# Two of sixteen edge chunks fetched by TensorE instead of GpSimd in hops 1 to 4 of a graph attention kernel

## The chip, the cores and the metric

One core of one Trainium2 chip. The metric is device time in microseconds (us), the median of repeated runs; smaller is better.

## The reference

A graph of 3125 nodes with 128 features each (eight heads of sixteen) and 100,000 edges, sorted by destination. Two layers with residuals, all in fp32: an attention layer that diffuses over five hops, then three graph convolutions.

```python
h  = relu(layernorm(x))
# layer 0
hn = layer_norm(h, ln1_g, ln1_b)
fh, ft, fe = hn @ W_head.T, hn @ W_tail.T, hn @ W_ent.T        # each (3125, 8, 16)
e  = einsum('ehd,xhd->eh', leaky_relu(fh[src] * ft[dst], 0.2), attn)
e  = e * log(deg)[dst][:, None] / 16
a  = softmax of e over the edges of each dst
f  = fe
for _ in range(5):
    msg = f[src] * a[:, :, None]
    f   = 0.85 * segment_sum(msg, dst, n) + 0.15 * fe
rst = f + h
x  = x + feed_forward(layer_norm(rst, ln2_g, ln2_b)) + rst
# layer 1
norm = dinv[src] * edge_weight * dinv[dst]                     # with self loops
g  = relu(layernorm(x))
three times: g = segment_sum((g @ W)[src] * norm, dst, n) + b  # relu between
out = x + g
```

The hops, `f[src]` above all, are what the change touches.

## The kernel before

**Tiles.** The nodes lie in 25 buckets (`NB`) of 125 (`BN`), a node a partition. The sorted edges are cut at bucket bounds into items of at most 128 edges, an edge a partition: 806 of them, padded to 816. A turn handles sixteen items (`PER_ITER`) in four groups (`SLOTS`) of four (`G`); there are 51 turns (`ITERS`), and the last ten of them have fifteen real items (`FULL_ITERS` is 41).

**Stages.** Setup and sorting; the projection to fh, ft and fe (matmuls at L969, copied from PSUM by ScalarE at L770); a pass of bf16 one-hots that counts degrees (L1418); the score pass, in which GpSimd gathers rows `fh|fe` of each edge's source from `tab_he` (L670), TensorE makes the tail rows by one-hots (L1008), VectorE multiplies (L1445) and reduces them to scores (L1434), and SyncE (SP) stores the gathered fe rows as `edge_fe` (L545); the softmax by scans; hop 0, which loads `edge_fe` back by plain DMA; hops 1 to 4; the feed-forward; the three convolutions, which multiply by a dense adjacency matrix `adj` kept in DRAM (adds at L1664).

**A hop (1 to 4).** The sums of the hop before lie in PSUM banks 0 to 6. VectorE adds them to 0.15 fe into `na`, one instruction for each bank (L1599); SP and ScalarE store `na` to DRAM as `tab_f` (L573, L842); TensorE clears the banks (L879). Then, group by group:
- ScalarE (`stage_pass`, L733 to L740) copies four columns of source indices to `stage`, once the group's slot is free (`groups_done`).
- GpSimd (`gather_pass`, L660 to L673) waits for the stage and issues one indirect DMA for each item, 128 rows of 512 bytes into `ga`. There are four slots.
- VectorE (`message_groups`, L1222) multiplies the gathered rows by the attention shares (`weigh`, L1213), and makes the next group's destination one-hots `hot` (`onehots`, L1164).
- TensorE (`sum_groups`, L886) multiplies hot by ga, four items a group, into the bucket's columns of PSUM (L906); in hop 1 also hot by the edge weights into one column (L903).

**The adjacency, beside the hops.** In the first 44 turns (`BUILD_ITERS`) of each of the four hops two "steps" of `adj` are built. For a step, VectorE makes a one-hot `hot_p` (L1183) and four weighted one-hots `prod` (L1187) in `build_factors`; TensorE multiplies them into four cells of PSUM bank 7 (L895, the cell products); VectorE takes the cells up, one after the other (L1198, `build_sums`), which frees the bank (`acc_ready`); SP stores them.

**What sets the order.** It is written out by hand: each engine runs its own program, and semaphores hold them together. In message_groups, the factors of step u are made ahead, in the odd group before it (k odd), and the sums are taken in the even group (k even):

```python
weigh(r, k)
...onehots of the next group...
if r0 < BUILD_ITERS and k % 2 == 0:
    build_sums(s, r, k // 2)
elif r0 < BUILD_ITERS and (k < SLOTS - 1 or r1 < BUILD_ITERS):
    dve.wait_ge(got_second[k_], led_at(s, r_))
    build_factors(s, r_, k_ // 2)
```

GpSimd's queue in the hops holds nothing but gathers, ScalarE's only the staging.

## Time and profile before

| | |
|---|---|
| median of 3 runs | 6490.11 us (6485.56 to 6499.33) |
| the profiled execution, its span | 6489.3 us |
| score pass | 143 to 1316 us |
| hop 0 | 1494 to 1821 us |
| hops 1 to 4 | 1821 to 5917 us |
| convolutions | 6030 to 6489 us |
| TensorE (PE) busy | 4021.0 us, 62% |
| GpSimd (POOL) busy | 3899.4 us, 60% |
| VectorE (DVE) busy | 3634.5 us, 56% |
| ScalarE (ACT) busy | 410.7 us, 6% |

The profile is one execution, read from the start of its span. PE are matmuls, PEld the loads of their weights, which overlap them. A row of a timeline gives start, duration, engine, line, operation, output and inputs by the program's names (U and gap are arenas that hold many of the tiles named above; ps is PSUM), and in brackets how long the engine had been idle and what ended that. "issue" is idle time in which the engine waited for nothing that the profile shows. PEclk is the granted clock of TensorE: 1.00 is 2.4 GHz, 0.50 is 1.2 GHz. A matmul in fp32 stands there as several records.

### The profile page before, as it was taken

How to read it: one execution, taken by the hardware profiler on the slowest of the kernel's cores; microseconds unless marked ns; L12 is line 12 of the kernel's file. 1: busy time of each engine (PE TensorE's matmuls, PEld its weight loads, DVE VectorE, ACT ScalarE, POOL GpSimd, SP SyncE). 2: the span in 40 equal slices, each digit the busy share in tenths (PEclk: the TensorE clock that was granted, in tenths of full speed). 3: DMA queues.
4: the chain of work that ended last, by engine and by line, in shares of the span. 5: the costliest groups of instructions: out<-in, count | busy, mean ns of one | idle time of the engine just before them, and what ended most of it. 6: DMA issues, size and time to landing. Idle time of an engine off the chain costs nothing.

```text
span 6489.3 us, 89996 instructions
## 1 busy us (share of the span) xinstructions
PE 4021.0 (62%) x19868; PEld 3618.8 (56%) x19869; DVE 3634.5 (56%) x7020; ACT 410.7 (6%) x1409; POOL 3899.4 (60%) x4074
## 2 busy tenths in 40 slices
PE   3655544615779989865555545555545555555899
PEld 1444544515678888855544535444544444543899
DVE  7765656688865555545555535555535555544211
ACT  0111111110000000000000000000000000001000
POOL 1577766701057777767777767777776777773000
PEclk9655555558965555555555555565555555556999
DMA  3355566504633333223333323332222233332576
GB/s 75 101 144 156 146 159 138 157 15 147 179 97 78 78 79 79 72 68 78 78 79 79 78 62 79 78 80 78 78 62 78 78 80 78 78 71 83 215 272 231
DMA packets 527258, 671.90 MB, mean 104 GB/s; under 512 B 102531, under 2 KB 411212, under 8 KB 516717
## 3 DMA queue, kind: packets, MB, share of 16 engines
q0 software_dynamic: 143008, 320.73, 19.1%
q1 hardware_dynamic: 373160, 337.55, 17.0%
q10 hardware_dynamic: 11044, 13.10, 0.9%
q8 instruction: 18, 0.29, 0.0%
q14 instruction: 28, 0.22, 0.0%
HBM read 511.17 MB, written 161.03 MB: 104 GB/s over the span
## 4 chain that ended last, share of the span: by engine, by line
POOL 27%; PE 23%; issue 21%; DMA 14%; DVE 11%; ACT 2%; DVEq 1%; POOLq 0%; ACTq 0%; SPq 0%; PEldq 0%; PEld 0%
POOL U L670 27%; DMA U<-tab_f,stage 9%; PE ps L906 7%; PE ps L1120 7%; PE ps L895 5%; DMA U<-edge_fe 2%; DVE gap L1187 2%; PE ps L1008 2%; DMA U<-tab_he,stage 1%; DVE U L1213 1%; DVE U L1556 1%; DVE U L1528 1%; ACT stage L733 1%; DVE ex_it L1434 1%; DVEq L1187 1%
## 5 line engine op out<-in xcount | busy, mean ns | idle before, releaser
L670 POOL DMA_INDIRECT U<-tab_f,stage x3224 | 3054.3, 947 | 1325.6 <-issue 863.6
L906 PE MATMUL ps<-U 128*125 128x128 f32 x8160 | 2006.7, 400 | 1040.4 <-DVE U L1213 1038.5
L906 PEld LDWEIGHTS ps<-U 128*125 128x125 f32 x8160 | 1667.2, 289 | 1174.9 <-issue 1174.9
L1213 DVE TENSOR_TENSOR U<-U,ex_it 128x512 f32<-128x512 f32 x1020 | 715.6, 702 | 1021.1 <-DMA U<-tab_f,stage 1018.8
L1164 DVE TENSOR_TENSOR U<-dloc,iota_p 128x500 f32<-128x500 f32 x1225 | 839.1, 685 | 531.5 <-DMA U<-tab_f,stage 482.2
L670 POOL DMA_INDIRECT U<-tab_he,stage x806 | 792.5, 983 | 444.3 <-issue 237.7
L895 PE MATMUL ps<-gap 128*128 128x125 f32 x2816 | 723.8, 436 | 459.0 <-DVE gap L1187 458.2
L895 PEld LDWEIGHTS ps<-gap 128*128 128x128 f32 x2816 | 627.1, 328 | 545.4 <-DVE gap L1187 543.1
L1008 PE MATMUL ps<-U 125*128 x1632 | 422.4, 440 | 445.4 <-ACT U L786 445.4
L1008 PEld LDWEIGHTS ps<-U 125*128 125x128 f32 x1632 | 363.3, 327 | 504.9 <-issue 504.9
L1198 DVE SCALAR_TENSOR_TENSOR gap<-gap,U,ps 128x125 f32<-128x125 f32 x1408 | 485.2, 345 | 153.3 <-DVE gap L1198 41.2
L903 PEld LDWEIGHTS ps<-w_it,U 128*125 128x125 f32 x1632 | 439.0, 329 | 152.9 <-issue 152.5
L733 ACT COPY stage<-src_it 128x4 int32 (+1 forms) x1023 | 197.3, 193 | 5143.1 <-PE ps L906 3841.7
L903 PE MATMUL ps<-w_it,U 128*125 x1632 | 361.6, 291 | 119.5 <-DVE U L1213 119.4
L1187 DVE TENSOR_SCALAR gap<-iota_p,U,raw 128x125 f32<-128x125 f32 x1408 | 403.1, 349 | 0.0
L1445 DVE TENSOR_TENSOR U<-U,ps 128x512 f32<-128x512 f32 x204 | 140.7, 690 | 404.6 <-DMA U<-tab_he,stage 255.1
L1183 DVE TENSOR_TENSOR gap<-U,iota_p 128x512 f32<-128x512 f32 x352 | 243.6, 692 | 209.4 <-DMA U<-tab_f,stage 209.4
L1001 PE MATMUL ps<-ident,U 128*125 128x128 f32 x816 | 217.4, 422 | 40.1 <-DVE U L1164 40.1
L1653 DVE TENSOR_TENSOR U<-ps,gap 128x125 f32<-128x125 f32 x75 | 21.6, 289 | 380.6 <-PE ps L1120 380.6
L1001 PEld LDWEIGHTS ps<-ident,U 128*125 128x125 f32 x816 | 197.8, 333 | 42.0 <-DVE U L1164 41.7
L1120 PE MATMUL ps<-ex_it,U 125*128 125x125 f32 x1500 | 171.5, 274 | 2.2 <-DVE ex_it L1647 2.2
L1120 PE MATMUL ps<-U 125*128 125x125 f32 x1500 | 172.4, 273 | 0.0
(243 smaller groups left out, 2105.9 us busy)
## 6 DMA issues: line engine op xcount, KB each, us to landing
adj<-gap SPq DMA_DIRECT2D x1408, 64.0 KB
edge_fe<-U SPq DMA_DIRECT2D x204, 256.0 KB, 2.5
U<-edge_fe SPq DMA_DIRECT2D x204, 256.0 KB, 3.0
U<-tab_f,stage POOLq DMA_INDIRECT x3224, 2.5
ex_it<-adj SPq DMA_DIRECT2D x30, 1600.0 KB, 6.2
U<-adj SPq DMA_DIRECT2D x30, 1600.0 KB, 6.2
fe_a<-adj SPq DMA_DIRECT2D x15, 1600.0 KB, 6.1
U<-tab_he,stage POOLq DMA_INDIRECT x806, 2.9
```

The costliest lines, as they stand in the source:

```text
L670: pool.indirect_dma_start(to[:, k, j, :], None, table, bass.IndirectOffsetOnAxis(ap=stage[:, k, j:j + 1], axis=0)).then_inc(landed[k], 16)
L733: nc.scalar.copy(stage[:, to, :], src_it[:, bass.ds(item_of(r, k, ahead), G)]).then_inc(staged, 1)
L895: mm = nc.tensor.matmul(ps[:, 7 * BANK + j * CELL:7 * BANK + (j + 1) * CELL], hot_p[:, u, j, :], prod[:, u, j, :], start=True, stop=True)
L903: nc.tensor.matmul(ps[0:BN, bass.ds(b + W_SUMS, 1)], hot[:, k, j, :], w_it[:, bass.ds(r * PER_ITER + (k * G + j), 1)], start=False, stop=F ...
L906: mm = nc.tensor.matmul(ps[0:BN, bass.ds(b * F, F)], hot[:, k, j, :], ga[:, k, j, :], start=False, stop=False, skip_group_check=True)
L1001: t = nc.tensor.transpose(bank(k % 2)[0:BN, j * P:(j + 1) * P], hot[:, k, j, :], ident[:])
L1008: mm = nc.tensor.matmul(bank(2 + k % 2)[:, j * F:(j + 1) * F], hot_t[:, k % 2, j, :], nb_pad[0:BN, bass.ds(b, 1), :].rearrange("p b f -> p ...
L1120: mm = nc.tensor.matmul(bank(u, BN).rearrange("p (w d) -> p w d", d=WN), rows_[0:BN, b, :], cells[:, :, b, :], start=(b == 0), stop=(b == ...
L1164: return v.tensor_tensor(to[:, (k + ahead) % SLOTS], dloc[:, bass.ds(item_of(r, k, ahead), G)].unsqueeze(2).to_broadcast([P, G, BN]), iota ...
L1187: ins = v.tensor_scalar(prod[:, u, j, :], iota_bn, win_b[:, bass.ds(i, 1)], win_w[:, bass.ds(i, 1)], ALU.is_equal, ALU.mult)
L1198: ins = v.scalar_tensor_tensor(out=win_acc[:, u, j, 0:CELL], in0=before, scalar=win_same[:, bass.ds(win_item(s, r, u, j), 1)], in1=ps[:, 7 ...
L1213: v.tensor_tensor(rows_, rows_, by, ALU.mult).then_inc(msgs_ready, 1)
```

## The change

In hops 1 to 4 the last two items of each turn's sixteen are no longer gathered by GpSimd. For each of them a one-hot of the source nodes (125 nodes x 25 buckets x 128 edges, bf16, 819 KB) is made once, in the score pass, by VectorE (`make_picks`), and stored to DRAM by SP. In each hop ScalarE's queue loads the two picks of a turn back. The node table is split into three bf16 parts, high, mid and low (`split_table`: ScalarE copies, VectorE subtracts), and TensorE multiplies one-hot by parts, 25 matmuls of 384 columns, into bank 7 (`gather_rows`); VectorE adds the three parts up and weighs the row (`weigh_gathered`). Both fetches come in even groups. In the building turns `build_factors` moves from the odd group ahead to the even group, behind `weigh_gathered`, and the cell products and `build_sums` move to the odd group, since they use the same bank. The reload of `x` moves behind the last hop, because the low parts lie in its tile. Cut to its core:

```diff
+ON_PE = 2
+PE_CHUNK = CHUNKS - ON_PE
+SPLIT = 3
+KEY_BASE = 0x3000
...
+        picks = sb("picks", [P, ON_PE, NB, P], BF16)
+        src_row = sb("src_row", [P, ON_PE, P], BF16)
+        node_key = sb("node_key", [P, NB, REP], BF16)
...
+            sp.wait_ge(src_keys, 1)
+            for n in range(steps):
+                sp.dma_start(item_src_d.rearrange("(k n) c e -> n c k e", n=steps)[n],
+                             src_key[n * CHUNKS + PE_CHUNK:(n + 1) * CHUNKS]).then_inc(srcs_out, 16)
...
                         sp.dma_start(edge_fe[:, bass.ds(item_of(r, k), G), :],
                                      ga_wide[:, k, :, F:2 * F]).then_inc(stored[k], 16)
+                        if k % 2:
+                            t = k // 2
+                            sp.wait_ge(picks_made[t], r + 1)
+                            sp.dma_start(picks_d[bass.ds(r, 1), t].rearrange("o p n -> (o p) n"),
+                                         picks[:, t].rearrange("p b e -> p (b e)")).then_inc(picks_out[t], 16)
+                            load_src_row(r + 1, t)
...
-                        for j in range(G - (k == SLOTS - 1 and r0 >= FULL_ITERS)):
+                        if table is tab_he:
+                            here = G - (k == SLOTS - 1 and r0 >= FULL_ITERS)
+                        else:
+                            here = G - (k == SLOTS - 1) * ON_PE
+                        for j in range(here):
...
                         act.wait_ge(groups_done, r * SLOTS + (s * GROUPS + k + 1))
                         stage_group(r, k)
+                        if k % 2 == 0:
+                            t = k // 2
+                            act.dma_start(picks[:, t].rearrange("p b e -> p (b e)"),
+                                          picks_d[bass.ds(r, 1), t].rearrange("o p n -> (o p) n")
+                                          ).then_inc(picks_in[t], 16)
+
+            def split_table(n):
+
+                for k in range(BANKS):
+                    b0, b1 = bank_buckets(k)
+                    act.wait_ge(sums_out, n * BANKS + k + 1)
+                    nc.scalar.copy(split_of(b0, b1)[0:BN, :, 0, :], na[0:BN, b0:b1]).then_inc(high_ready, 1)
+                for k in range(BANKS):
+                    b0, b1 = bank_buckets(k)
+                    act.wait_ge(rest_ready, n * BANKS + k + 1)
+                    nc.scalar.copy(split_of(b0, b1)[0:BN, :, 1, :], rest_of(k)).then_inc(mid_ready, 1)
...
             act.wait_ge(exp_out, -(-CI // BPB))
-            for p0, p1 in ((0, EVEN), (EVEN, BN)):
-                act.dma_start(x_sb[p0:p1], nodes_of(a["x"])[p0:p1]).then_inc(x_again, 16)
...
                 act.dma_start(rows_of(tab_f)[:, b0:b1], na[:, b0:b1]).then_inc(table_out, 16)
+                split_table(s - 1)
+                for t in range(ON_PE):
+                    act.wait_ge(picks_out[t], 16 * (ITERS + 1))
                 stage_pass(s)
...
+            act.wait_ge(groups_done, SLOTS + HOPS * GROUPS)
+            for p0, p1 in ((0, EVEN), (EVEN, BN)):
+                act.dma_start(x_sb[p0:p1], nodes_of(a["x"])[p0:p1]).then_inc(x_again, 16)
...
+            def gather_rows(s, r, t, building):
+                if building:
+                    pe.wait_ge(acc_ready, r * BSLOTS + (steps_before(s) + t + 1))
+                else:
+                    pe.wait_ge(rows_used, r * ON_PE + (picked_before(s) * ON_PE + t))
+                pe.wait_ge(picks_in[t], r * 16 + 16 * (picked_before(s) + 1))
+                for b in range(NB):
+                    mm = nc.tensor.matmul(bank(7, SPLIT * F), picks[0:BN, t, b, :],
+                                          split_of(b, b + 1)[0:BN].rearrange("p b n f -> p (b n f)"),
+                                          start=(b == 0), stop=(b == NB - 1))
+                mm.then_inc(rows_gathered, 1)
             def sum_groups(s, r0, r1, building):
+                if s and r0 == 0:
+                    pe.wait_ge(split_ready, s * BANKS)
+                if s and not building:
+                    pe.wait_ge(acc_ready, steps_before(s + 1) + 1)
                 with pe.Fori(r0, r1) as r:
                     for k in range(SLOTS):
-                        if building and k % 2 == 0:
+                        if s and k % 2 == 0:
+                            gather_rows(s, r, k // 2, building)
+                        if building and k % 2:
                             u = k // 2
                             pe.wait_ge(prod_ready, r * BSLOTS + (steps_before(s) + u + 1))
 
-                            pe.wait_ge(acc_ready, r * BSLOTS + (steps_before(s) + u + 1))
+                            pe.wait_ge(rows_used, r * ON_PE + (picked_before(s) * ON_PE + u + 1))
...
+            def weigh_gathered(s, r, t):
+                dve.wait_ge(rows_gathered, r * ON_PE + (picked_before(s) * ON_PE + t + 1))
+                row = ga[:, SLOTS - 1, G - ON_PE + t]
+                v.tensor_reduce(row, bank(7, SPLIT * F).rearrange("p (n f) -> p f n", n=SPLIT), AX.X,
+                                ALU.add).then_inc(rows_used, 1)
+                dve.wait_ge(rows_used, r * ON_PE + (picked_before(s) * ON_PE + t + 1))
+                row = row.rearrange("p (h d) -> p h d", h=HEADS)
+                v.tensor_tensor(row, row, by, ALU.mult)
...
             def message_groups(s, r0, r1):
...
+                        if k < SLOTS - 1:
+                            dve.wait_ge(got[k], got_at(s, r, k, r0))
+                            weigh(r, k).then_inc(msgs_ready, 1)
+                        else:
+                            weigh(r, k, G - ON_PE).then_inc(msgs_ready, 1)
...
-                        if r0 < BUILD_ITERS and k % 2 == 0:
+                        if k % 2 == 0:
+                            weigh_gathered(s, r, k // 2)
+                        if r0 < BUILD_ITERS and k % 2:
                             build_sums(s, r, k // 2)
-                        elif r0 < BUILD_ITERS and (k < SLOTS - 1 or r1 < BUILD_ITERS):
-
-                            dve.wait_ge(got_second[k_], led_at(s, r_))
-                            build_factors(s, r_, k_ // 2)
+                        elif r0 < BUILD_ITERS:
+
+                            if k == 0:
+                                dve.wait_ge(got_second[k_], led_at(s, r_))
+                            build_factors(s, r, k // 2)
+            def split_table(n):
+
+                def rests(k):
+                    b0, b1 = bank_buckets(k)
+                    dve.wait_ge(high_ready, n * BANKS + k + 1)
...
+                    v.tensor_tensor(rest_of(k), na[0:BN, b0:b1], split_of(b0, b1)[0:BN, :, 0, :],
+                                    ALU.subtract).then_inc(rest_ready, 1)
+
+                def lows(k):
+                    b0, b1 = bank_buckets(k)
+                    dve.wait_ge(mid_ready, n * BANKS + k + 1)
+                    v.tensor_tensor(split_of(b0, b1)[0:BN, :, 2, :], rest_of(k), split_of(b0, b1)[0:BN, :, 1, :],
+                                    ALU.subtract).then_inc(split_ready, 1)
+
+                for k in range(BANKS + 2):
+                    if k < BANKS:
+                        rests(k)
+                    if k >= 2:
+                        lows(k - 2)
...
+                    link(v.tensor_scalar(row_b.bitcast(I32), row_i[0], float(KEY_BASE), None, ALU.add))
+                    link(v.tensor_copy(src_key, row_b.bitcast(BF16)[:, :, 0:2 * P:2]))
...
+            def make_picks(r, t):
+                dve.wait_ge(src_row_in[t], r * 16 + 16)
+                dve.wait_ge(picks_out[t], r * 16 + 16)
+                by = [P, NB, P // REP, REP]
+                v.tensor_tensor(picks[:, t].rearrange("p b (m q) -> p b m q", q=REP),
+                                src_row[:, t].rearrange("p (m q) -> p m q", q=REP).unsqueeze(1).to_broadcast(by),
+                                node_key[:].unsqueeze(2).to_broadcast(by), ALU.is_equal).then_inc(picks_made[t], 1)
...
             def score_groups(r0, r1):
                         onehots(hot, r, k, 1).then_inc(msgs_ready, 1)
+                        if k % 2 == 0:
+                            make_picks(r, k // 2)
```

**TensorE, the start of a hop's building turns, before.** L895 are the cell products, L906 the sums of a group (its first of four; ISA rows carry waits, TENSOR_LOAD reads bucket numbers).

```order
L895 MATMUL ps<-gap 128x125 [waits acc_ready,prod_ready]
L895 MATMUL ps<-gap 128x125 x3
...
L460 TENSOR_LOAD bucket_row
...
L906 ISA [waits msgs_ready]
L906 MATMUL ps<-U 125x128
```

The cell products stand ahead of the even group's sums and wait for the factors and the bank. The same place after the change, where L982 is the fetch, L1002 the cell products, L1013 the sums:

```order
L980 ISA [waits acc_ready]
L982 MATMUL ps<-U,picks 128x384 [waits picks_in0]
L982 MATMUL ps<-U,picks 128x384 x15
L982 MATMUL ps<-split_high,picks 128x384 x9
...
L1013 ISA [waits msgs_ready]
L1013 MATMUL ps<-U 125x128
...
L1000 REGISTER_ALU [waits prod_ready]
L1002 MATMUL ps<-gap 128x125 [waits rows_used]
L1002 MATMUL ps<-gap 128x125 x3
...
L982 MATMUL ps<-U,picks 128x384 [waits picks_in1,acc_ready]
```

The fetch now stands ahead of the even group's sums and waits for the bank and the pick; the cell products stand ahead of the odd group's sums and wait for `rows_used`, which VectorE's reduce of the fetch raises.

**VectorE, an even group and the odd group behind it, before.** L1213 is weigh, L1164 onehots, L1198 build_sums, L1183 and L1187 build_factors.

```order
L1164 ISA [waits got_first3,groups_done]
L1164 TENSOR_TENSOR U<-dloc,iota_p 128x500
L1198 ISA [waits acc_out1,cell_sums]
L1198 SCALAR_TENSOR_TENSOR gap<-gap,U,ps 128x125
...
L1213 ISA [waits got3]
L1213 TENSOR_TENSOR U<-U,ex_it 128x512
...
L1164 ISA [waits got_first0]
...
L1183 ISA [waits got_second0]
L1183 TENSOR_TENSOR gap<-U,iota_p 128x512
L1187 ISA
L1187 TENSOR_SCALAR gap<-iota_p,U,raw 128x125
```

The same engine after the change, from the even group's one-hots to the odd group's sums; L1271 is onehots, L1327 and L1331 weigh_gathered, L1289 the first of build_factors, L1319 weigh, L1304 build_sums:

```order
L1271 ISA [waits got_first1,groups_done]
L1271 TENSOR_TENSOR U<-dloc,iota_p 128x500
...
L1327 TENSOR_REDUCE U<-ps 128x128 [waits rows_gathered]
L1331 ISA [waits rows_used]
L1331 TENSOR_TENSOR U<-U,ex_it 128x128
L1289 ISA [waits got_second1]
L1289 TENSOR_TENSOR gap<-U,iota_p 128x512
...
L1319 TENSOR_TENSOR U<-U,ex_it 128x512
...
L1301 ISA [waits cell_sums]
L1304 ISA [waits acc_out0]
L1304 SCALAR_TENSOR_TENSOR gap<-gap,U,ps 128x125
```

The factors, which followed the odd group's weighing, now stand behind `weigh_gathered` and so behind the wait for the fetch; the sums stand in the odd group.

## Rows read from the trace of the kernel before

**Rows 1.** The page's part 1, busy time by engine.
```profile
PE 4021.0 (62%) x19868; PEld 3618.8 (56%) x19869; DVE 3634.5 (56%) x7020; ACT 410.7 (6%) x1409; POOL 3899.4 (60%) x4074
```

**Rows 2.** Who waited for whom, GpSimd, 1829 to 5912 (us in total, times, longest us).
```profile
POOL U L670 <- issue: 863.6, 2833, 0.4
```

**Rows 3.** Timeline of GpSimd in hop 1 (start us, us, engine, line, out<-in, idle before).
```profile
2207.78 0.95 POOL L670 DMA_INDIRECT U<-tab_f,stage  x1 [0.31 <-issue]
```

**Rows 4.** Timeline where hop 1 starts, and the sums at its end.
```profile
1820.97 3.87 DVE L1599 TENSOR_TENSOR U<-ps,fe_a 125x512 f32<-125x512 f32 x7
...
1824.90 3.16 PE L879 MATMUL ps<-zeros 1*128 1x512 bf16 x7 [8.94 <-DVE U L1599]
...
1829.81 1.02 POOL L670 DMA_INDIRECT U<-tab_f,stage  x1 [301.53 <-DMA tab_f<-U]
...
2845.31 3.88 DVE U L1599 x7
```

**Rows 5.** Timeline of TensorE in the projection and in hop 0.
```profile
113.19 4.75 PE L969 MATMUL ps<-w_qkv,U 128*125 128x384 f32 x14 [0.64 <-ACT U L770]
...
1601.16 1.14 PE L906 MATMUL ps<-U 128*125 128x128 f32 x8 [0.22 <-DVE U L1213]
```

**Rows 6.** Windows: busy us by engine (PE, PEld, DVE, ACT, POOL), PEclk, DMA share, GB/s.
```profile
110.00:115.00 5.00, 4.36 (x14) 2.29 (x13) 2.31 (x4) 1.94 (x4) 0.00 (x0) 1.00 0.00 0
...
850.00:900.00 50.00, 22.78 (x95) 20.44 (x94) 23.87 (x39) 5.05 (x15) 33.14 (x35) 0.50 0.83 177
...
1600.00:1700.00 100.00, 78.00 (x550) 65.34 (x550) 87.61 (x138) 0.00 (x0) 0.00 (x0) 1.00 0.60 180
...
1900.00:2200.00 300.00, 270.14 (x1201) 257.73 (x1200) 174.27 (x390) 11.59 (x60) 227.13 (x240) 0.50 0.30 79
...
3004.00:3005.00 1.00, 0.07 (x1) 0.00 (x0) 0.41 (x2) 0.19 (x1) 0.69 (x2) 1.00 0.27 61
...
3007.00:3008.00 1.00, 1.00 (x8) 0.91 (x6) 0.68 (x1) 0.00 (x0) 0.76 (x1) 0.64 0.54 144
...
3200.00:3700.00 500.00, 277.38 (x1201) 249.81 (x1201) 292.08 (x651) 19.32 (x100) 378.38 (x400) 0.58 0.30 79
```

**Rows 7.** Groups by line: busy us, mean ns of one | idle before.
```profile
L1434 DVE TENSOR_REDUCE ex_it<-U 128x512 f32 (+1 forms) x204 | 138.4, 678 | 0.0
...
L1418 DVE TENSOR_TENSOR U<-U 128x500 bf16<-128x500 bf16 x204 | 69.2, 414 | 0.7 <-DVE U L1414 0.4
...
L1664 DVE TENSOR_TENSOR U<-ps,h 125x128 f32 (+1 forms) x25 | 7.3, 291 | 4.4 <-PE ps L1107 4.4
...
L770 ACT COPY U<-ps 125x512 f32<-125x512 f32 (+1 forms) x14 | 6.9, 543 | 14.8 <-PE ps L969 14.8
```

**Rows 8.** Timeline of one built step in hop 1, VectorE and TensorE.
```profile
2204.33 0.69 DVE L1183 TENSOR_TENSOR gap<-U,iota_p 128x512 f32<-128x512 f32 x1 [0.56 <-DMA U<-tab_f,stage]
...
2204.94 1.11 DVE L1187 TENSOR_SCALAR gap<-iota_p,U,raw 128x125 f32<-128x125 f32 x4
...
2206.17 2.01 PE L895 MATMUL ps<-gap 128*128 128x125 f32 x8
...
2208.05 0.68 DVE L1164 TENSOR_TENSOR U<-dloc,iota_p 128x500 f32<-128x500 f32 x1 [0.54 <-DMA U<-tab_f,stage]
...
2208.65 1.81 DVE L1198 SCALAR_TENSOR_TENSOR gap<-gap,U,ps 128x125 f32<-128x125 f32 x4
...
2219.18 0.34 DVE L1198 SCALAR_TENSOR_TENSOR gap<-gap,U,ps 128x125 f32<-128x125 f32 x1 [0.15 <-DVE gap L1198]
```

**Rows 9.** Timeline of the score pass, VectorE and GpSimd.
```profile
708.59 0.69 DVE L1445 TENSOR_TENSOR U<-U,ps 128x512 f32<-128x512 f32 x1 [1.40 <-PE ps L1008]
...
713.01 0.69 DVE L1445 TENSOR_TENSOR U<-U,ps 128x512 f32<-128x512 f32 x1 [1.23 <-PE ps L1008]
...
718.60 0.96 POOL L670 DMA_INDIRECT U<-tab_he,stage  x1 [0.30 <-issue]
```

**Rows 10.** DMA issues: KB each, us to landing.
```profile
ex_it<-adj SPq DMA_DIRECT2D x30, 1600.0 KB, 6.2
```

More of the change, by code:

```diff
@@ L211, in gnn_stack @@
         ga = ga_flat.rearrange("p (s n) -> p s n", s=SLOTS)[:, :, 0:G * F].rearrange("p s (g f) -> p s g f", g=G)
+        rest = ga_flat.rearrange("p (s n) -> p s n", s=SLOTS)[:, :, G * F:2 * G * F]
+        split_low = x_sb.rearrange("p b f -> p (b f)")[:, 0:16 * SPLIT * F // 2].bitcast(BF16).rearrange(
+            "p (b n f) -> p b n f", n=SPLIT, f=F)
         ffa = ga_flat[:, 0:FFC * BPB * BN].rearrange("p (c n) -> p c n", c=FFC)
@@ L293, in gnn_stack, with split_of, rest_of @@
         turned_q = hot_flat[:, 0:RING * BN].rearrange("p (u n) -> p u n", n=BN)
+        def split_of(b0, b1):
+            return split_low[:, b0:b1] if b1 <= 16 else split_high[:, b0 - 16:b1 - 16]
+        def rest_of(k):
+            b0, b1 = bank_buckets(k)
+            return rest[0:BN, k % SLOTS, 0:(b1 - b0) * F].rearrange("p (b f) -> p b f", f=F)
+        src_keys = sem("src_keys")
+        srcs_out = sem("srcs_out")
+        src_row_in = [sem(f"src_row_in{t}") for t in range(ON_PE)]
+        picks_made = [sem(f"picks_made{t}") for t in range(ON_PE)]
+        picks_out = [sem(f"picks_out{t}") for t in range(ON_PE)]
+        picks_in = [sem(f"picks_in{t}") for t in range(ON_PE)]
+        high_ready = sem("high_ready")
+        rest_ready = sem("rest_ready")
+        mid_ready = sem("mid_ready")
+        split_ready = sem("split_ready")
+        rows_gathered = sem("rows_gathered")
+        rows_used = sem("rows_used")
         win_counted = sem("win_counted")
@@ L424, in got_at, with picked_before @@
                 return r * (16 * each) + 16 * (before + each)
-            skipped = PAD_ITEMS * s
+            assert s == 0
             if r0 < FULL_ITERS:
-                return r * (16 * each) + 16 * (before + each - skipped)
-            return r * (16 * (each - 1)) + 16 * (before - skipped + FULL_ITERS + each - 1)
+                return r * (16 * each) + 16 * each
+            return r * (16 * (each - 1)) + 16 * (FULL_ITERS + each - 1)
         def led_at(s, r):
             return r * 16 + 16 * (ITERS * (s - 1) + 1)
+        def picked_before(s):
+            return (s - 1) * ITERS
         def cut(*at):
@@ L529, in _, with load_src_row @@
             sp.dma_start(rows_of(tab_he[:, F:2 * F]), x_sb).then_inc(table_out, 16)
+            def load_src_row(r, t):
+                sp.dma_start(src_row[:, t, :], item_src_d[bass.ds(r, 1), t, :].rearrange(
+                    "o e -> (o e)").partition_broadcast(P)).then_inc(src_row_in[t], 16)
+            sp.wait_ge(srcs_out, 16 * steps)
+            for t in range(ON_PE):
+                load_src_row(0, t)
             for r0, r1 in cut(0, WIN_OUT_AT, FULL_ITERS, ITERS):
@@ L713, in _ @@
                 pool.wait_ge(table_out, 16 * (2 + s * len(PARTS)))
-                for r0, r1 in cut(0, FULL_ITERS, ITERS):
-                    gather_pass(staged_before(s), tab_f, ga, r0, r1)
+                gather_pass(staged_before(s), tab_f, ga)
         @block.scalar
@@ L842, in _ @@
                 act.dma_start(rows_of(tab_f)[:, b0:b1], na[:, b0:b1]).then_inc(table_out, 16)
+                split_table(s - 1)
+                for t in range(ON_PE):
+                    act.wait_ge(picks_out[t], 16 * (ITERS + 1))
                 stage_pass(s)
@@ L1396, in _ @@
                                                 op1=ALU.add))
-                    v.scalar_tensor_tensor(out=row_f[0], in0=row_f[0], scalar=float(NB), in1=row_b, op0=ALU.mult,
-                                           op1=ALU.add).then_inc(rows_ready, 1)
+                    link(v.scalar_tensor_tensor(out=row_f[0], in0=row_f[0], scalar=float(NB), in1=row_b, op0=ALU.mult,
+                                                op1=ALU.add))
+                    dve.sem_inc(rows_ready, 1)
+                    link(v.tensor_scalar(row_b.bitcast(I32), row_i[0], float(KEY_BASE), None, ALU.add))
+                    link(v.tensor_copy(src_key, row_b.bitcast(BF16)[:, :, 0:2 * P:2]))
+                    dve.sem_inc(src_keys, 1)
             dve.wait_ge(rows_turned, 3)
@@ L1605, in _ @@
                     v.tensor_scalar(dinv[0:BN], stat[0:BN, 0, :], 1e-30, None, ALU.max).then_inc(var_ready, 1)
+                if n < HOPS - 1:
+                    split_table(n)
                 if n == HOPS - 2:
```

40 lines of the change are left out of this document (27 added, 13 removed).

## The prediction

> **What bounds the kernel now.** I read the page first, then who waited for whom, then the timeline of one hop, then windows for TensorE's clock. The page [rows 1] shows no engine above 62%, so the share of busy time names no bound; the stage does. In hops 1 to 4, GpSimd's largest wait by far [rows 2] is for no other engine: 863.6 us are "issue", 0.3 us behind a gather. The timeline [rows 3] shows one of the gathers, that follow each other like this through the whole hop: 0.95 of work and 0.30 of issue, 1.25 us apart. 806 gathers x 1.25 = 1007.5 us, and from a hop's sums to the next it is 1024 us [rows 4]. So GpSimd sets the pace: 20.0 us for a turn of sixteen items, 18.75 in the last ten turns, which have fifteen.
>
> **The saving on GpSimd's side.** 714 gathers a hop instead of 806, so 17.5 us a turn. If GpSimd stayed the bound, 92 x 1.25 x 4 = 460 us would go. What decides is whether the other engines can turn in 17.5 us.
>
> **The new chain.** In 44 of a hop's 51 turns the adjacency is built beside the sums. PSUM bank 7 now serves two things in turn: a row fetch (25 matmuls), and the cell products (4 matmuls). The rows of the order say what waits: TensorE starts a fetch when build_sums has emptied the bank, VectorE waits for the whole fetch before its reduce, the factors stand behind the reduce on VectorE, the cell products wait for the factors, the sums for the products, and the next fetch for the sums. Before, the factors stood ahead of all that, and the products waited for nothing new. So half a turn is a ring, each part priced by a row:
> - the fetch: 25 matmuls of 384 bf16 columns. The nearest row is L969 [rows 5]: 14 records, seven fp32 matmuls of 384 columns, in 4.75 us, with the clock at 1.00 in that stretch [rows 6]. Less a tail of 0.17 (what the seven bank clears of 512 columns, 3.16 us [rows 4], take beyond 7 x 512 columns at 1.2 GHz) that is 0.654 a matmul, 4.1 times 384 columns at 2.4 GHz: four passes of 0.163 each, of which bf16 should need one. 25 x 0.163 + 0.17 = 4.26 us at 2.4 GHz; 25 x 384 / 1200 + 0.17, about 8.35, at 1.2 GHz.
> - the reduce of 128x384: L1434 takes 678 ns for 512 columns, L1664 291 ns for 128 [rows 7]; the line between them gives 0.55. The wait for it 0.15 (as between the steps of L1198 [rows 8]) and the multiply 0.29, less 0.09 of overlap with the next start: 0.90 in all.
> - the factors: from L1183's start to the last L1187's end 2204.33 to 2206.05 [rows 8]: 1.72; with some longer ones 1.76.
> - then on VectorE a weighing and a one-hot, 1.2 (0.60 from start to start, as from L1164 at 2208.05 to L1198 at 2208.65, and 0.68 for the second, less the overlap), with the cell products beside them (2.01 us for eight records at 1.2 GHz [rows 8], about 1.06 at 2.4): 1.2 at full clock. The second half's weighing is of two items only, 0.25 less, and then the products' 1.12 bound.
> - the sums: 1.81 [rows 8].
> - hand-overs between engines, four: 0.25. From L1187's end at 2206.05 to the products' start at 2206.17 [rows 8] it is 0.12, part of it TensorE's own work before; I take half of that for each.
>
> 4.26 + 0.90 + 1.76 + 1.2 + 1.81 + 0.25 = 10.18; twice that, less 0.1 for the second half's shorter weighing, is 20.26: **20.2 us a turn with TensorE at 2.4 GHz.** At 1.2 GHz fetch and products add 4.1 and 1.0 a half: **30.4.** Both lie above GpSimd's 17.5: GpSimd will wait, and what was its spare becomes idle time. The weighing and the one-hot of an even group fit inside the fetch, and VectorE then has nothing to do for 3 us of it. The group's own matmuls, 1.14 us at full clock [rows 5], stay beside the reduce and factors, or the sums.
>
> **Which clock.** The windows [rows 6]: hop 0 with TensorE busy 78% and gaps of some 0.3 us has 1.00. Hop 1, busy 90%, has 0.50 throughout. Hop 2, busy 55%, has 0.58, and that is an alternation: 1.00 in 3004 to 3005, just behind a piece of unbroken work, and on its way back to 0.50 in 3007 to 3008. The new ring at full clock has 4.3 us dense, then 3.3 us of work in short pieces over the remaining 5.8: denser than hop 2, lumpier than hop 0. The dense piece will raise the clock in every half, and the piece behind it may lower it. I take an eighth of the way from 20.2 to 30.4 in hops 2 to 4: 21.5. In hop 1, where the one-column matmuls of w_it lengthen each group and today's clock is 0.50 in spite of 90% busy, I take three tenths: 23.3. Both ends stay for the range.
>
> **A hop's balance.** Before: the gathers take 1007.5, and a tail of 8 follows. After: (1) ACT stages only behind split_table, which must see seven high copies (0.54 each, by L770 [rows 7]), and then eight VectorE steps of 0.6 to the last rest and its copy; started at 1824.9 [rows 4], the first stage falls at 1834.4 and the first gather at 1834.7, 4.9 later than now. The first group lands 7.5 later, and the first fetch, at 1.2 GHz from 1835.4, ends at 1843.8; counted back by 4.26 the ring starts 9.7 behind today's first gather. (2) 44 turns of X. (3) Seven turns without building: GpSimd, which has only waited for free slots, is ahead by nearly three groups, 14.3 us of issue, so 7 x 17.5 - 14.3 = 108.2 are left, and the tail is as before. Hop after minus hop before: 9.7 + 44 X + 108.2 - 1007.5 = **44 X - 889.6**. At 21.5 that is 56.4, three times 169; at 23.3 it is 135.6. Hops: +305.
>
> **The rest.** In the score pass each turn makes two picks on VectorE, 3200 columns each. L1418, bf16, took 414 ns for 500 [rows 7], L1164, fp32, 0.68 [rows 8]: 1.8 us each, at most 3.5. Its loop of scores can turn in 4.42 us (708.59 to 713.01 [rows 9]), against GpSimd's four gathers of 0.96 and 0.30, 5.04 a group, and VectorE waits 1.2 to 1.4 in it; a pick of 1.8 adds 0.5 to every second one, which stays under 5.04: nothing. Storing the picks is 1.64 MB a turn; by the 1600 KB loads (6.2 us [rows 10]) that is 6.3 us of DMA in 20, hidden where the DMA engines have room, not where the keys load (a share of 0.83 in 850 to 900 [rows 6]). Some ten turns there at 2.5 us: 25; the bounds are 0 and 51 x 6.3 = 321. In the hops the picks' loads are asked for a whole turn ahead and cost nothing; if that cover went, 3.2 us a fetch. Two more VectorE steps on 896 columns ahead of the projection, 1 us each by L1164's 0.68 for 500: 2. The reload of x behind the last group, beside 3.9 us of sums and an add over all nodes: 1. Sum 28. The profiled execution (span 6489.3) lies 0.8 under the median, so the sum stands on the median: 6490 + 305 + 28 = 6823, **6820 us.**
>
> **The rivals.**
> - *Full clock throughout* (for it: the ring keeps TensorE busy 75%, hop 0 kept 1.00 at 78%; against it: the gaps of 2 us). X = 20.2: 4 x (-0.8) + 28, so 6515. The ring's price is good to 0.3 a half, X from 19.6 to 20.8: 6410 to 6620. Break-even is X = 20.06. Chance 0.27.
> - *GpSimd keeps the pace, and it gets faster.* This needs half a turn in 8.75 us, 1.35 under my ring; the only part that is large enough is the fetch, at 2.9 us instead of 4.26, 116 ns a matmul. Then X = 17.5 to 17.7, and 4 x (44 x 17.6 - 889.6) + 28 = -433: 6060. The 0.163 of [rows 5] speaks against it. Chance 0.06. The Trainium skill (TensorE: Matmul & The Clock Gate, Back-to-back issue gap) gives sustained spacings of about 81 ns for 128 columns and 131 ns for 512 in a stream of weight loads and matmuls; by the line between them 384 columns would take some 114 ns (an estimate from that page), and the fetch 2.9 us. The trace does not agree: its own 384-column passes took 163 ns each, and the sum goes by them.
> - *The lower clock holds longer.* With half the way, X = 25 in all hops: 4 x 210 + 28, 7360; at 30.4 it is 8310. For it: hop 1's 0.50 at 90% busy. Against it: the fetch is dense enough to raise the clock each time. Chance 0.13.
> - *The picks' traffic stalls the score pass* by 100 to 300 with the full clock in the hops: 6590 to 6790. Chance 0.04.
> - *The forecast*, 0.50, with its own range of 6560 to 7060.
>
> **The numbers.** A measurement of this kernel tells about 0.2%, 13 us, from no change. Faster: the second rival's 0.06 and a third of the first, 0.09: 0.15. Same: a seventh of the first and a sliver of the forecast, 0.05. Slower: 0.80. The range leaves out the second rival, the foot of the first and the third's times: 6430 to 7080.
>
> **What would show it.** Right: GpSimd's idle time in building turns changes from "issue" to ACT's staging; the gathers come in groups with gaps; VectorE waits longest for the fetch in its reduce; turns of 20.2 to 23, the granted clock between 0.75 and 1.00, highest inside the fetch; the seven last turns at 17.5; the first gather of a hop 5 us later. Wrong: gathers still 1.25 apart through a building hop, so that the ring is shorter than 8.75 a half; or a fetch that isn't 4.3 to 8.4 us; or a score pass that grows by over 100.

## The result, and the profile after

The changed kernel takes **6757.09 us** (median of 4 runs, 6750.36 to 6764.93) against 6488.3 (4 runs): a ratio of 1.0414, 95% interval 1.0399 to 1.0429. It is slower, 63 us under the forecast of 6820. The profiled execution, the longest of the four, has a span of 6763.2 us, 273.9 more than the profiled one before. By stage, in us (in brackets the length or start before and now):

| stage | forecast | measured |
|---|---|---|
| score pass, first gather to last (1165.7, now 1276.2) | +25 | +110.5 |
| the rest up to the start of hop 1 (1820.97, now 1924.39) | +2 | -7.1 |
| hop 1 (1024.3, now 1046.7) | +135.6 | +22.3 |
| hops 2 to 4 (1021.9, 1022.6, 1023.0, now 1069.2, 1068.6, 1062.6) | +169.2 | +132.9 |
| behind the hops (576.5, now 591.8) | +1 | +15.3 |
| sum | +333 | +273.9 |

So the forecast had the hops 150 too dear and the rest 90 too cheap; the 15.3 of the last stage come from this one execution, as the section on the reload of x shows. First the ring: the timeline of one half turn in hop 2, without the weight loads. Rows 8 and 3 show the same steps before.

```profile
3500.49 2.77 PE L982 MATMUL ps<-U,picks 125*128 125x384 bf16 x16 [1.22 <-DVE gap L1304]
...
3503.10 1.63 PE L982 MATMUL ps<-split_high,picks 125*128 125x384 bf16 x9
...
3504.56 1.04 PE L1013 MATMUL ps<-U 128*125 128x128 f32 x8
3504.76 0.56 DVE L1327 TENSOR_REDUCE U<-ps 128x128 f32<-128x384 f32 x1 [2.33 <-PE ps L982]
3505.49 0.29 DVE L1331 TENSOR_TENSOR U<-U,ex_it 128x128 f32<-128x128 f32 x1 [0.17 <-DVE U L1327]
3505.70 0.69 DVE L1289 TENSOR_TENSOR gap<-U,iota_p 128x512 f32<-128x512 f32 x1
...
3506.30 1.10 DVE L1293 TENSOR_SCALAR gap<-iota_p,U,raw 128x125 f32<-128x125 f32 x4
3506.71 1.00 POOL L738 DMA_INDIRECT U<-tab_f,stage  x1 [2.80 <-ACT stage L800]
...
3507.54 1.15 PE L1002 MATMUL ps<-gap 128*128 128x125 f32 x8 [1.94 <-DVE gap L1293]
...
3508.94 1.82 DVE L1304 SCALAR_TENSOR_TENSOR gap<-gap,U,ps 128x125 f32<-128x125 f32 x4 [0.35 <-PE ps L1002]
...
3510.82 2.77 PE L982 MATMUL ps<-U,picks 125*128 125x384 bf16 x16 [1.25 <-DVE gap L1304]
```

From one fetch to the next it is 10.33 us, and the steps follow each other as the prediction has them: the fetch 4.24 (forecast 4.26), reduce and multiply 0.94 (0.90), factors 1.70 (1.76), then 1.54 to the sums' start (1.2 and a hand-over), sums 1.82 (1.81). GpSimd stood idle 2.80 before its gather, for ScalarE's staging. Who waited for whom in hop 1, 2000 to 2800 (us in total, times, longest):

```profile
POOL U L738 <- issue: 143.7, 469, 1.0
POOL U L738 <- ACT stage L800: 57.0, 76, 3.6
...
DVE U L1327 <- PE ps L982: 205.7, 78, 4.8
```

The groups by line of gathers and picks over the whole run (busy us, mean ns | idle before):

```profile
L738 POOL DMA_INDIRECT U<-tab_f,stage x2856 | 3045.6, 1066 | 1490.1 <-issue 774.4 <-ACT stage L800 715.7
...
L738 POOL DMA_INDIRECT U<-tab_he,stage x806 | 907.0, 1125 | 442.7 <-issue 233.8 <-ACT stage L800 121.8 <-DMA tab_he<-U 87.0
...
L1595 DVE TENSOR_TENSOR picks<-src_row,node_key 128x3200 bf16<-128x3200 bf16 x102 | 185.5, 1819 | 0.0
```

VectorE's longest wait is for the fetch. GpSimd's "issue" is still the 0.30 behind each gather; what is new is that it waits 76 times for its staging, about once in each half turn: it set the pace [rows 2] and now waits. But a gather's mean is 1066 ns, 947 before, and in the score pass 1125, 983 before: fourteen gathers take 14 x (1.066 + 0.30) = 19.1 us a turn, and not the 17.5 that the prediction left them. TensorE's granted clock, the column behind the five engines' busy times, in windows as in [rows 6]:

```profile
2000.00:2100.00 100.00, 86.31 (x635) 67.84 (x635) 62.16 (x150) 3.87 (x20) 75.26 (x69) 1.00 0.48 152
...
3000.00:3500.00 500.00, 350.04 (x2312) 251.25 (x2310) 293.14 (x709) 18.37 (x95) 361.53 (x337) 0.97 0.47 147
...
4140.00:4150.00 10.00, 7.29 (x38) 4.92 (x37) 6.12 (x15) 0.39 (x2) 7.77 (x8) 0.74 0.51 154
```

Hop 1 has 1.00 nearly throughout (0.50 before) and a building turn of 20.58 us on average, from the first reduce of a turn to that of the next. Hops 2 to 4 have 0.97, most turns of 20.6 and seven or eight of 23 to 24 in each hop where the clock falls for some us (0.74 in the third row; 0.85 to 0.93 over such a turn, 1.00 over each of the others), 21.04 to 21.12 on average. Behind the last sums VectorE waits for x:

```profile
6171.42 4.48 ACTq L934 DMA_DIRECT2D U<-in_x  x2
...
6196.16 2.29 DVE L1254 TENSOR_REDUCE stat<-U 125x16 f32<-125x2048 f32 x1 [17.21 <-DMA U<-in_x]
```

### The profile page after: what moved, and what is told of

Same layout as the page of the kernel before. It is cut to its first block, busy times and chain, and to the rows that moved or that the text cites. A ratio compares the mean times of both kernels' runs of the same rounds, so it can differ in the third digit from the quotient of the medians.

```text
span 6763.2 us, 114264 instructions
## 1 busy us (share of the span) xinstructions
PE 4626.1 (68%) x30068; PEld 3600.2 (53%) x30069; DVE 4014.9 (59%) x7997; ACT 437.0 (6%) x1465; POOL 4005.9 (59%) x3707
## 3 DMA queue, kind: packets, MB, share of 16 engines
q10 hardware_dynamic: 69796, 347.36, 15.4%
## 4 chain that ended last, share of the span: by engine, by line
PE 42%; DVE 22%; issue 14%; POOL 9%; DMA 6%; DVEq 4%; ACT 1%; POOLq 0%; ACTq 0%; SPq 0%; PEldq 0%; PEld 0%
PE ps L982 25%; POOL U L738 9%; DVE gap L1304 7%; PE ps L1227 6%; PE ps L1002 6%; DVE gap L1293 3%; DVE U L1327 3%; DMA U<-tab_he,stage 3%; DMA U<-edge_fe 2%; PE ps L1013 2%; DVEq L1293 1%; DVEq L1304 1%; DVE U L1319 1%; DVE gap L1289 1%; DVE U L1720 1%
## 5 line engine op out<-in xcount | busy, mean ns | idle before, releaser
L738 POOL DMA_INDIRECT U<-tab_f,stage x2856 | 3045.6, 1066 | 1490.1 <-issue 774.4
L982 PE MATMUL ps<-U,picks 125*128 125x384 bf16 x6528 | 1212.3, 342 | 397.0 <-DVE gap L1304 354.3
L1013 PE MATMUL ps<-U 128*125 128x128 f32 x8160 | 1263.2, 287 | 152.5 <-DVE U L1319 150.5
L1013 PEld LDWEIGHTS ps<-U 128*125 128x125 f32 x8160 | 1061.1, 191 | 223.0 <-issue 204.2
L738 POOL DMA_INDIRECT U<-tab_he,stage x806 | 907.0, 1125 | 442.7 <-issue 233.8
L982 PEld LDWEIGHTS ps<-U,picks 125*128 125x128 bf16 x6528 | 634.6, 102 | 889.4 <-issue 285.7
L1271 DVE TENSOR_TENSOR U<-dloc,iota_p 128x500 f32<-128x500 f32 x1225 | 835.7, 682 | 82.8 <-DMA U<-tab_f,stage 38.0
L1319 DVE TENSOR_TENSOR U<-U,ex_it 128x512 f32<-128x512 f32 x1020 | 655.7, 643 | 357.3 <-DMA U<-tab_f,stage 200.1
L1327 DVE TENSOR_REDUCE U<-ps 128x128 f32<-128x384 f32 x408 | 228.1, 559 | 1049.2 <-PE ps L982 1049.0
L1002 PE MATMUL ps<-gap 128*128 128x125 f32 x2816 | 406.0, 287 | 598.7 <-DVE gap L1293 598.7
L1002 PEld LDWEIGHTS ps<-gap 128*128 128x128 f32 x2816 | 341.0, 191 | 664.5 <-issue 559.5
L1304 DVE SCALAR_TENSOR_TENSOR gap<-gap,U,ps 128x125 f32<-128x125 f32 x1408 | 488.1, 347 | 295.8 <-PE ps L1002 142.9
L982 PE MATMUL ps<-split_high,picks 125*128 125x384 bf16 x3672 | 663.4, 326 | 0.0
L982 PEld LDWEIGHTS ps<-split_high,picks 125*128 125x128 bf16 x3672 | 360.5, 98 | 241.7 <-issue 5.0
L1010 PEld LDWEIGHTS ps<-w_it,U 128*125 128x125 f32 x1632 | 250.0, 189 | 14.4 <-issue 7.8
```

The costliest lines, as they stand in the source:

```text
L738: pool.indirect_dma_start(to[:, k, j, :], None, table, bass.IndirectOffsetOnAxis(ap=stage[:, k, j:j + 1], axis=0)).then_inc(landed[k], 16)
L982: mm = nc.tensor.matmul(bank(7, SPLIT * F), picks[0:BN, t, b, :], split_of(b, b + 1)[0:BN].rearrange("p b n f -> p (b n f)"), start=(b == ...
L1002: mm = nc.tensor.matmul(ps[:, 7 * BANK + j * CELL:7 * BANK + (j + 1) * CELL], hot_p[:, u, j, :], prod[:, u, j, :], start=True, stop=True)
L1010: nc.tensor.matmul(ps[0:BN, bass.ds(b + W_SUMS, 1)], hot[:, k, j, :], w_it[:, bass.ds(r * PER_ITER + (k * G + j), 1)], start=False, stop=F ...
L1013: mm = nc.tensor.matmul(ps[0:BN, bass.ds(b * F, F)], hot[:, k, j, :], ga[:, k, j, :], start=False, stop=False, skip_group_check=True)
L1271: return v.tensor_tensor(to[:, (k + ahead) % SLOTS], dloc[:, bass.ds(item_of(r, k, ahead), G)].unsqueeze(2).to_broadcast([P, G, BN]), iota ...
```

## The experiments

**Do the picks' loads make the gathers slow, and do these set the turn?**

```diff
-                            act.dma_start(picks[:, t].rearrange("p b e -> p (b e)"),
-                                          picks_d[bass.ds(r, 1), t].rearrange("o p n -> (o p) n")
-                                          ).then_inc(picks_in[t], 16)
+                            act.sem_inc(picks_in[t], 16)
```

> Leaves out the loads of the picks in the hops: TensorE fetches with the last two picks of the score pass every time, so the fetched rows are those of other edges; waits, matmuls and their sizes are the same. Theory (the ring through bank 7 sets a building turn, and the slower gathers only use up GpSimd's spare): GpSimd's gathers in the hops go back from a mean of 1.07 to 1.09 us to 0.95, GpSimd waits longer for ScalarE's staging, and a building turn stays at 20.6 us; what goes is the disturbed turns of 23 to 24 us in hops 2 to 4 (mean 21.04, so up to 19 us a hop), some 3.5 at each start where TensorE waits for the first pick, and up to 10 in the last seven turns: 6640 to 6757. Rival (the gathers, made slower by the loads' traffic, set the turn): 14 x 0.13 = 1.8 us a turn go, the turn is 18.8, and the time is about 6757 - 176 x 1.8 = 6440.

Measured, in one run: 6731.27. Turns of 20.61 in hop 1 and 21.00 to 21.05 in the others; the hops are 2 to 7 us shorter each, 1.1 to 1.8 of it at their start. The rival's 18.8 falls, and the ring stands. But the gathers stayed at 1.063: what slows them isn't the loads' traffic. The turns of 23 us stayed too, six or seven in each of hops 2 to 4. So both of these parts of my theory fell.

**Is the stores' traffic the cost of the score pass, or the picks' making?** First without the stores (and the loads, which would find nothing), then with stores but a compare of one bucket instead of 25.

```diff
-                            sp.dma_start(picks_d[bass.ds(r, 1), t].rearrange("o p n -> (o p) n"),
-                                         picks[:, t].rearrange("p b e -> p (b e)")).then_inc(picks_out[t], 16)
+                            sp.sem_inc(picks_out[t], 16)
```

> Leaves out the stores of the picks in the score pass and their loads in the hops; the picks are still made. From the first gather of the score pass to its last it was 1165.8 us before the change and 1276.2 after. Theory (the stores' traffic makes GpSimd's gathers slower, mean 983 before and 1125 ns after): the pass goes back to 1165 to 1185, the mean gather to 0.98 to 1.00. Rival (the 1.82 us that VectorE takes for each pick delays the groups): the pass stays above 1250. The hops as without the loads alone.

```diff
-                by = [P, NB, P // REP, REP]
-                v.tensor_tensor(picks[:, t].rearrange("p b (m q) -> p b m q", q=REP),
+                by = [P, 1, P // REP, REP]
+                v.tensor_tensor(picks[:, t, 0:1].rearrange("p b (m q) -> p b m q", q=REP),
...
-                                node_key[:].unsqueeze(2).to_broadcast(by), ALU.is_equal).then_inc(picks_made[t], 1)
+                                node_key[:, 0:1].unsqueeze(2).to_broadcast(by), ALU.is_equal).then_inc(picks_made[t], 1)
```

> VectorE compares only the first of the 25 buckets (128 columns instead of 3200) and the rest of a pick is zero; it is stored and loaded in full. So the fetched rows lack 24 of 25 buckets. Theory (the stores' traffic is the cost of the score pass): the score pass stays at 1276, within 15, and the total within 20 of 6757. Rival (making the picks on VectorE is the cost): the pass falls to 1165 to 1185 and the total by about 100.

Measured, in one run each: without stores 6744.96, the pass 1287.3 and the mean gather 1144 ns: the stores cost nothing. With the small compare 6655.52, the pass 1186.5, the mean gather 999. So the making is the cost of 90 of the 110 us, and it shows in GpSimd's gathers. Where, the timeline of the changed kernel shows, in the score pass and in hop 1:

```profile
707.51 0.96 POOL L738 DMA_INDIRECT U<-tab_he,stage  x1 [0.30 <-issue]
...
708.42 1.82 DVE L1595 TENSOR_TENSOR picks<-src_row,node_key 128x3200 bf16<-128x3200 bf16 x1
708.77 2.30 POOL L738 DMA_INDIRECT U<-tab_he,stage  x1 [0.30 <-issue]
...
2310.20 0.42 DVE L1319 TENSOR_TENSOR U<-U,ex_it 128x256 f32<-128x256 f32 x1
...
2310.39 1.64 POOL L738 DMA_INDIRECT U<-tab_f,stage  x1 [0.30 <-issue]
2310.54 0.67 DVE L1271 TENSOR_TENSOR U<-dloc,iota_p 128x500 f32<-128x500 f32 x1
```

A gather that starts while VectorE makes a pick, weighs or makes one-hots ends 0.81 to 0.83 us after that instruction's end, or, where a second of them follows without a gap as in hop 1 here, after the second one's: 708.42 + 1.82 + 0.83 = 711.07; 2310.54 + 0.67 + 0.82 = 2312.03. In the kernel before, VectorE weighed when a gather had landed, most often 0.03 to 0.34 us behind the start of the next one, and a gather that had started first, be it by less than 0.05 us, took 0.95 as always [rows 3]. The new theory: such an instruction, with both inputs in SBUF, holds a gather that starts in it.

It accounts for the score pass: 98 gathers start in a pick, all of them are held, and they lose 91 us together. Another 20 go in the step behind it (L1613, which reads the gathered rows twice): 97 gathers start in it, 54 before. The gathers of the pass take 114.5 us more in all, and the pass is 110.5 longer.

**The same work in pieces, or with one input in PSUM.**

```diff
+                part = NB // 5
+                by = [P, part, P // REP, REP]
+                for b in range(0, NB, part):
+                    ins = v.tensor_tensor(picks[:, t, b:b + part].rearrange("p b (m q) -> p b m q", q=REP),
...
+                                          node_key[:, b:b + part].unsqueeze(2).to_broadcast(by), ALU.is_equal)
```

> A pick is made by five VectorE instructions of five buckets (640 columns) instead of one of 3200; nothing else is changed. Theory (a gather that starts while a VectorE instruction with two inputs in SBUF runs is held until that instruction ends: one that started 0.35 us into a pick of 1.82 took 2.30 instead of 0.96): the hold is at most one piece, some 0.45 us, instead of up to 1.5; the score pass falls from 1276 us between first and last gather to 1190 to 1220, and the time to 6670 to 6700. Rival 1 (VectorE's own time for the picks delays the groups): five pieces take longer than one, the pass stays at 1276 or grows: 6757 to 6790. Rival 2 (GpSimd isn't let in between instructions that follow without a gap): 1260 to 1290.

```diff
+            key_ps = ps[:, 7 * BANK + 256:7 * BANK + 256 + NB * REP]
+            link(v.tensor_copy(key_ps, node_key[:].rearrange("p b q -> p (b q)")))
-                                node_key[:].unsqueeze(2).to_broadcast(by), ALU.is_equal)
+                                key_ps.rearrange("p (b q) -> p b q", q=REP).unsqueeze(2).to_broadcast(by),
+                                ALU.is_equal)
```

> The 100 node keys that a pick is compared with are copied to PSUM (a bank that TensorE doesn't touch in the score pass) and read from there, so that the instruction that makes a pick has one input in SBUF instead of two; as the second input is fp32 in PSUM it may run at half the rate, 3.3 us instead of 1.82. Theory (a gather is held only by a VectorE instruction with both inputs in SBUF): the picks hold no gather although they take longer; the mean gather of the score pass falls from 1.125 to 0.98 to 1.02, the pass from 1276 to 1180 to 1215, the time to 6660 to 6700. Rival (any VectorE instruction at work holds a gather that starts in it, for as long as it runs): the holds grow, the mean gather to 1.2 to 1.35, the pass to 1330 to 1430 and the time to 6810 to 6910.

Measured: in pieces 6703.23, ratio to the kernel before 1.033 (1.0314 to 1.0346), the pass 1217.6, the mean gather 1035: the pass as the theory had it, at the upper end, and the time 3 us beyond. VectorE's work for the picks did not shrink by this, so of the 110 us the hold itself costs at least the 59 that went. With the key in PSUM, the groups by line, and behind them the timeline of one pick:

```profile
L738 POOL DMA_INDIRECT U<-tab_he,stage x806 | 789.4, 979 | 558.1 <-ACT stage L800 271.3 <-issue 199.6 <-DMA tab_he<-U 87.3
...
L1597 DVE TENSOR_TENSOR picks<-src_row,ps 128x3200 bf16<-128x3200 bf16 x102 | 355.1, 3481 | 0.0
```

```profile
705.03 3.48 DVE L1597 TENSOR_TENSOR picks<-src_row,ps 128x3200 bf16<-128x3200 bf16 x1
705.59 0.95 POOL L738 DMA_INDIRECT U<-tab_he,stage  x1 [0.30 <-issue]
...
706.85 0.96 POOL L738 DMA_INDIRECT U<-tab_he,stage  x1 [0.30 <-issue]
...
708.12 0.96 POOL L738 DMA_INDIRECT U<-tab_he,stage  x1 [0.30 <-issue]
```

Three gathers start while a pick is made and take 0.95 to 0.96; the mean is back at 979. In all, 204 gathers start in a pick here, and none of them takes over 0.97. That shows the hold, and that for this instruction it needs the second input in SBUF. The time is 6752.21 and the pass 1273.6 all the same: a pick now takes 3.48 us, 170 us more over 102 of them, and GpSimd waits 271.3 us for its staging instead of 121.8. I had expected a pass of 1180 to 1215 and 6660 to 6700; the gain went into VectorE's lateness. The Trainium skill (SBUF — State Buffer, Who interferes with whom) states that a VectorE instruction with two SBUF inputs contends with a GpSimd instruction that reads SBUF. The trace agrees for a gather, which reads `stage`, where it starts second: 98 of 98 were held in picks. The other way round nothing is held: in the kernel before, 805 weighings of 512 columns started in a gather and took 0.70 us at most. The Trainium skill also infers there that such a VectorE instruction doesn't hold up the writing of a DMA's descriptors; here the gather took 2.30 us, and which step of it was held no run tells.

**The factors out of the ring.**

```diff
-                        if k % 2 == 0:
-                            weigh_gathered(s, r, k // 2)
                         if r0 < BUILD_ITERS and k % 2:
                             build_sums(s, r, k // 2)
                         elif r0 < BUILD_ITERS:
...
                             build_factors(s, r, k // 2)
+                        if k % 2 == 0:
+                            weigh_gathered(s, r, k // 2)
```

> build_factors stands ahead of weigh_gathered in the even group, so that VectorE makes the factors while TensorE fetches; nothing else is changed. Theory (the ring): the 1.76 us of factors leave the ring, half a turn of the ring falls from 10.3 to about 8.7, and GpSimd's fourteen gathers of 1.07 to 1.09 and 0.30 are next: a building turn of 19.2 to 19.6 instead of 20.6 to 21.0, 176 turns, 210 to 310 us less: 6450 to 6550. Rival 1 (the ring is not what bounds, the factors were hidden): 6740 to 6760. Rival 2 (the ring's other parts grow, since VectorE comes late to weigh): 6600 to 6700, with VectorE without idle time.

Measured: **6313.25, ratio 0.9727 (0.9711 to 0.9744): faster than the kernel before.** Who waited in hop 1, the same window as above:

```profile
POOL U L738 <- issue: 185.3, 608, 0.3
POOL U L738 <- ACT stage L800: 2.4, 8, 0.3
...
DVE U L1319 <- DMA U<-tab_f,stage: 185.2, 86, 6.7
DVE U L1327 <- PE ps L982: 15.4, 4, 6.2
```

VectorE's wait for the fetch went from 205.7 to 15.4 and turned into a wait for gathers; GpSimd waits for hardly anybody. The turn is 18.25 in hop 1 and 18.4 in the others, and fourteen gathers of 1.002 and 0.30 take 18.2. The time is below the 6450 to 6550 that I expected, as fewer gathers are held: 391 of 2856 take over 1.1 us instead of 554, and their mean fell from 1066 to 1002 ns. So the ring set the pace of the change, and its order of VectorE's steps alone decides the sign.

**What holds the clock.** A fetch of 128 columns instead of 384:

```diff
-                    mm = nc.tensor.matmul(bank(7, SPLIT * F), picks[0:BN, t, b, :],
-                                          split_of(b, b + 1)[0:BN].rearrange("p b n f -> p (b n f)"),
+                    mm = nc.tensor.matmul(bank(7, F), picks[0:BN, t, b, :],
+                                          split_of(b, b + 1)[0:BN, :, 0, :].rearrange("p b f -> p (b f)"),
```

> Leaves out the mid and low parts of the table in the fetch: 25 matmuls of 128 columns instead of 384, and a reduce over 128 elements. So the fetched rows have only bf16 precision. It tells what holds the clock. Theory (the unbroken stream of 384 columns is what keeps the granted clock at 0.97 to 1.00): with 128 columns TensorE mostly waits for weight loads as in hops 2 to 4 before the change, and the clock falls to 0.5 to 0.7; half a ring is then about 9.7 and the turn 19.3. Rival (the clock is held by how long TensorE is at work, loads of weights among it): it stays at 0.95 to 1.00, half a ring is 8.2, and GpSimd's fourteen gathers set the turn, 18.2 to 19. By both the time is 6350 to 6480, as the bank is needed 1.8 us less in each half.

Measured, in one run: 6402.56, turns of 19.1 in hop 1 and 18.7 in the others, the gathers at 1.032 (14 x 1.33 = 18.6: GpSimd again). The granted clock:

```profile
2000.00:2500.00 500.00, 441.44 (x3405) 422.59 (x3405) 311.24 (x789) 20.30 (x105) 387.89 (x368) 0.75 0.53 161
...
3000.00:3500.00 500.00, 311.60 (x2613) 283.94 (x2613) 316.29 (x801) 20.49 (x106) 386.06 (x375) 0.83 0.54 165
```

0.75 and 0.83, between the two expectations. Microsecond by microsecond, from 3000 to 3095, it is 1.00 for 6 to 17 us and then 0.50 for 3 to 10, not in step with the turns. So the long fetch holds the clock up better than the short one. The short one keeps TensorE at work for less of the time as well as in shorter pieces, so which of the two counts, and what decides when the clock falls, stays open.

**The reload of x.** SP's next loads wait for it:

```diff
             sp.wait_ge(hops_done, 1)
+            sp.wait_ge(x_again, 32)
```

> SP's first adjacency loads behind the last hop wait until x has been reloaded; nothing else is changed. After the change VectorE sits idle for 17.2 us there, until x has landed. Theory (the reload shares the DMA engines with three loads of 1.6 MB each that SP issues 4 us later): x, 1.56 MB, lands in 6 to 9 us, VectorE waits 0 to 3 us, and the time falls by 13 to 17: 6740 to 6745. Rival (the reload takes that long by itself, or the convolutions then wait for the adjacency): within 5 of 6757.

Measured: 6753.35 (6748.04 to 6757.89), no difference that can be told from 6757.09. VectorE's wait is 3.47 instead of 17.2, and the stage behind the hops 579.7 instead of 591.8. But that isn't the edit's doing: the other runs, which leave these loads as they were, have the short wait too. With the key in PSUM:

```profile
6182.42 2.29 DVE L1254 TENSOR_REDUCE stat<-U 125x16 f32<-125x2048 f32 x1 [3.87 <-DMA U<-in_x]
```

In the traces of all seven variants here that leave the order of these loads alone the wait is 3.2 to 4.6 and the stage 578.2 to 580.6. So the 17.2 belong to the one profiled execution, what caused them there is open, and the order of the loads is not shown to save anything; the rival was right.

**Together.**

> Factors ahead of weigh_gathered, picks made in five pieces, adjacency loads behind the reload of x, all three together. Theory: the three savings lie in different stages and add up: 6313 of the factors alone, less 55 to 85 for the pieces, less 13 to 17 for x: 6210 to 6245. Rival (the pieces or the x order do nothing): 6290 to 6313.

Measured: **6261.9 (6248.29 to 6264.78), ratio 0.9642 (0.9629 to 0.9655)**: 51 under the factors alone, less than expected. The gain lies in the score pass, 1214.2 against 1280.8 with the factors alone, and so comes from the pieces; the stage behind the hops is 579.6 against 578.8, so the loads' order adds nothing. With the keys in PSUM in place of the pieces:

> Factors ahead of weigh_gathered, the keys in PSUM, adjacency loads behind the reload of x. Theory: 6313 with the factors ahead, less 60 to 95 for the keys, less 4 to 12 for x: 6205 to 6250, at or below the 6262 of the version with picks in five pieces. Rival (VectorE, busy 3 us more a turn, delays the score groups): 6290 or more.

Measured: 6318.93, ratio 0.9738 (0.9725 to 0.9751), the pass 1270.3: no better than the factors alone, as with the keys in PSUM by themselves; the rival was right.

## Why the prediction was right, and where it was not

- **The ring** was right, step by step, within 0.2 us a half turn, and so was GpSimd's turn from the bound to a waiter. Moving one of its steps out of it moved the time by 444 us. The second rival, GpSimd at the pace, needed a fetch of 2.9 us; it took 4.24, 163 ns a matmul as [rows 5] had it. The sum's fetch at 1.2 GHz is wrong: 25 x 384 / 1200 + 0.17 is 8.17, not 8.35, which makes the slow turn 30.0 and the forecast some 12 us lower.
- **"Which clock"** was too low. In hop 1 I took three tenths of the way to 1.2 GHz because of [rows 6], 0.50 at 90% busy; it stayed at 1.00: 44 x (23.3 - 20.58) = 120 too much. In hops 2 to 4 the 21.5 came near the measured 21.1 by two errors that partly cancel: a turn with the clock at 1.00 takes 20.63 and not 20.2, and the clock's falls cost 0.5 and not 1.3. The first rival, the full clock throughout (19.6 to 20.8), was right for the turns of hop 1.
- **The hop's start** was right: in hop 1 the first gather starts 14.1 us behind the sums, 5.2 later than before (4.9 forecast). The first fetch also waited for its pick's load, which the sum hadn't: VectorE's first reduce came at 24.1 to 25.1, forecast 22.8, and without the loads at 22.4 to 23.6.
- **The score pass** failed in the step "a pick of 1.8 adds 0.5 to every second one, which stays under 5.04: nothing". The pick took 1.82, but it was priced on VectorE alone; a gather that it held took 2.30 instead of 0.96, and holds cost about 110 over the pass. The prediction named a pass that grows by over 100 as a sign of being wrong, and for this stage it was one. The 25 for the stores' traffic was wrong the other way: 0.
- **GpSimd's saving** of 2.5 us a turn was 0.9: [rows 3]'s 1.25 a gather was taken as fixed, and was a matter of when VectorE's instructions start. As GpSimd waited anyway, this cost no time here.
- **The reload of x** was mis-sized, though by little: the stage grew by 15.3 in the profiled execution, but by only 2 to 4 in the others, against 1 forecast. I had it covered by VectorE's work; VectorE waited 3.2 to 4.6 for it.
- **The total** came within 63 us by luck: the clock in hop 1, 120 too dear, and the score pass, 85 too cheap, have opposite signs. Either side alone, 150 or 90, would still have left it in the forecast's own range of 6560 to 7060.

## What to carry to other kernels

When a buffer is shared between two uses, write the steps from one release to the next as a ring and keep out of it all that doesn't need the buffer; here 1.7 us of factors, placed behind a wait instead of ahead of it, turned a gain of 2.7% into a loss of 4.1%. Price a VectorE instruction with two SBUF inputs on GpSimd's queue as well, by what starts while it runs. Two errors of opposite sign can hide in a good total, so compare stage by stage; and look at the same stage in a second execution before explaining it.
